# Pairs of projection matmuls from both row halves in two attentions, and a head feed forward of sixteen staggered chains

**Profile.** The page is one execution under the profiler, slowest core; times in us unless marked ns, Lnnn a source line. Parts: engine busy times, 40 slices in busy tenths (PEclk is TensorE's granted clock), DMA queues, the critical chain, the costliest instruction groups (busy, mean ns, idle before and its releaser), DMA issues. The chain is left out here.

```text
span 9334.3 us, 183555 instructions
## 1 busy us (share of the span) xinstructions
PE 7719.5 (83%) x55440; PEld 5388.7 (58%) x55632; DVE 5694.3 (61%) x15119; ACT 4269.9 (46%) x11851; POOL 2647.8 (28%) x3117
## 2 busy tenths in 40 slices
PE   1777999999998999999622999867778888778998
PEld 0455777666666666666422666644445555446776
DVE  1555777655555766776544666677767666454554
ACT  0222444465665766766411888733333333223443
POOL 5111455433332000000133454433332222002222
PEclk9766999999999999999765999988889999668999
DMA  1000000000000000000000000000000000000000
GB/s 29 0 0 0 0 0 0 0 0 0 0 0 13 2 2 2 2 2 3 1 0 0 1 0 0 0 0 0 0 0 0 0 0 0 0 0 0 0 0 18
DMA packets 22560, 18.23 MB, mean 2 GB/s; under 512 B 20784, under 2 KB 20912, under 8 KB 21680
## 3 DMA queue, kind: packets, MB, share of 16 engines
q1 hardware_dynamic: 18096, 13.49, 0.5%
q0 software_dynamic: 4096, 0.27, 0.1%
HBM read 9.55 MB, written 4.19 MB: 1 GB/s over the span
## 5 line engine op out<-in xcount | busy, mean ns | idle before, releaser
L1349 DVE TENSOR_REDUCE negmax<-bank 128x2 f32<-128x512 f32 (+4 forms) x2176 | 1149.8, 575 | 572.5 <-PE bank L1323 393.0
L1408 POOL TENSOR_TENSOR probs<-probs,rden 128x512 f32<-128x512 f32 (+2 forms) x1408 | 1053.1, 774 | 1440.3 <-DVE rden L1358 1161.8
L2509 PEld LDWEIGHTS bank<-weights,f_hidden 128*128 128x128 f32 x10240 | 1243.8, 193 | 297.5 <-DVE f_weighted L2730 147.1
L2509 PE MATMUL bank<-weights,f_hidden 128*128 128x64 f32 x10240 | 1315.7, 276 | 0.0
L1379 ACT ACTIVATE probs<-bank,negmax 128x128 f32<-128x128 f32 (+1 forms) x2560 | 1052.9, 438 | 113.5 <-DVE negmax L1349 111.9
L2485 PE MATMUL bank<-f_xT,weights 64*128 64x512 f32 x3624 | 1007.6, 649 | 109.4 <-DVE f_hidden L2739 59.1
L2567 ACT ACTIVATE f_hidden<-bank,weights 128x512 f32<-128x512 f32 x1032 | 653.4, 684 | 972.1 <-PE bank L2485 972.1
L1332 PEld LDWEIGHTS bank<-weights,probs 128*128 128x128 f32 x6912 | 818.5, 145 | 404.0 <-issue 344.9
L1332 PE MATMUL bank<-weights,probs 128*128 128x128 f32 x6912 | 1008.3, 278 | 29.0 <-POOL probs L1408 27.2
L1396 ACT ACTIVATE probsT<-bank 128x512 f32<-128x512 f32 (+2 forms) x960 | 540.9, 563 | 868.8 <-PE bank L1332 866.3
L221 POOL TENSOR_SCALAR rwork<-mv 128x4 f32<-128x4 f32 x364 | 82.9, 228 | 2876.0 <-DVE mv L197 2813.6
(11 more groups left out here) (335 smaller groups left out, 12961.1 us busy)
## 6 DMA issues: line engine op xcount, KB each, us to landing
out<-h SPq DMA_DIRECT2D x8, 512.0 KB, 6.7
turn_rows<-in_turns,ids POOLq DMA_INDIRECT x128, 2.3
weights<-in_image SPq DMA_DIRECT2D x1, 1296.0 KB, 8.0
weights<-in_image SPq DMA_DIRECT2D x1, 1284.5 KB, 15.0
weights<-in_image SPq DMA_DIRECT2D x1, 1240.0 KB, 8.9
weights<-in_image SPq DMA_DIRECT2D x1, 1189.0 KB, 11.4
masks_in<-in_masks SPq DMA_DIRECT2D x1, 960.0 KB, 4.9
weights<-in_image SPq DMA_DIRECT2D x1, 816.5 KB, 5.4
```

The lines of the kernel that those rows point to most:

```text
L1349: ins = v.tensor_reduce(self.nm[:, t % 4, k, r:r + n], b[:, c:c + n * w].rearrange("p (a b) -> p a b", a=n), AX.X, ALU.max, negate=True)
L1408: ins = p.tensor_tensor(x, x, self.rd[:, s, k, r:r + n].rearrange("p (a b) -> p a b", b=1).to_broadcast([P, n, w]), ALU.mult)
L2509: ins = pe.matmul(bank[:, at:at + C], hT[:, c % R, j * P:(j + 1) * P], self.w2[:, w * C:(w + 1) * C], start=(opens and j == 0 and e == 0) ...
```

**Starting point.**

| | before |
|---|---|
| median of 3 executions | 9331.36 us (9319.24 to 9334.42) |
| profiled execution, its own time | 9336.54 us |
| profiled execution, span | 9334.3 us |
| busy in the span | TensorE 7719.5 us (83%), VectorE 5694.3 (61%), ScalarE 4269.9 (46%), GpSimd 2647.8 (28%) |
| granted TensorE clock, mean | 0.896 of full speed |
| second attention, query projections (L1689): matmul busy time | 134.1 us, 256 instructions |
| head feed forward: first and last VectorE instruction on a chain's tiles start at | 4571.0 and 5116.0 us |
| routed attention: matmul busy time of its projections, L1799 and L1809 | 85.1 and 94.0 us, 128 instructions each |
| routed attention: TensorE at L1799 waited for VectorE to write the rotated keys | 79.6 us, 32 times |

**Task.**

```python
def _L1_attn_ref(x, Wq, bq, Wk, bk, Wv, bv, Wu, bu):
    b, t, e = x.shape
    h = Wq.shape[1] // e
    q = (x @ Wq + bq).reshape(b, t, h, e)
    k = (x @ Wk + bk).reshape(b, t, h, e)
    v = (x @ Wv + bv).reshape(b, t, h, e)
    scores = jnp.einsum('bihe,bjhe->bhij', q, k) / jnp.sqrt(jnp.asarray(e, jnp.float32))
    i = jnp.arange(t)[:, None]
    j = jnp.arange(t)[None, :]
    scores = jnp.where(j >= i, -jnp.inf, scores)
    scores = jnp.where(i == 0, 0.0, scores)
    att = jax.nn.softmax(scores, axis=-1)
    att = jnp.where(i == 0, 0.0, att)
    out = jnp.einsum('bhij,bjhe->bihe', att, v).reshape(b, t, h * e)
    return out @ Wu + bu

def _L1_ffn_ref(x, hl_w, hl_b, wq, wk, wv, gate_w, gate_b, ln_g, ln_b, fc1_w, fc1_b, fc2_w, fc2_b, fnorm_g, fnorm_b, fgate_w):
    B, S, H, NH, NE = (4, 256, 64, 4, 4)
    D = H // NH
    EPS = 1e-08

    def layernorm(x, g, b):
        m = jnp.mean(x, axis=-1, keepdims=True)
        v = jnp.mean((x - m) ** 2, axis=-1, keepdims=True)
        return (x - m) / jnp.sqrt(v + EPS) * g + b
    b, s, h = x.shape
    nh, d, _ = wk.shape
    ne = wq.shape[1]
    sx = jnp.einsum('bsh,ndh->bnsd', x, hl_w) + hl_b[None, :, None, :]
    pad = sx == 0
    ...
    mixed = jnp.einsum('bnsed,bnse->bnsd', out.reshape(b, nh, s, ne, d), gs)
    resid = sx[jnp.arange(nh), jnp.arange(nh)]
    hn = layernorm(mixed + resid, ln_g, ln_b)
    f_n = jnp.transpose(hn, (0, 2, 1, 3)).reshape(b, s, h)
    fx = f_n.reshape(b, s, nh, d)
    pm = fx == 0
    hx = jnp.where(pm, 0.0, fx @ fc1_w.T + fc1_b)
    hx = jax.nn.relu(hx)
    hx = jnp.where(pm, 0.0, hx @ fc2_w.T + fc2_b)
    hx = layernorm(hx + fx, fnorm_g, fnorm_b)
    fout = hx.reshape(b, s, h)
    fg = jax.nn.softmax(fout @ fgate_w.T, axis=-1)
    return (fout.reshape(b, s, nh, d) * fg[..., None]).reshape(b, s, h)

# inside _L2_ffn_ref: the routed block's attention, with rotary embeddings
    h = _rmsnorm(x, ln1_w)
    q = (h @ wq.T).reshape(Bx, Tx, NH, HD).transpose(0, 2, 1, 3)
    k = (h @ wk.T).reshape(Bx, Tx, NKV, HD).transpose(0, 2, 1, 3)
    v = (h @ wv.T).reshape(Bx, Tx, NKV, HD).transpose(0, 2, 1, 3)
    cos, sin = _rope_tables(Tx)
    cos, sin = (cos[None, None], sin[None, None])
    q = q * cos + _rotate_half(q) * sin
    k = k * cos + _rotate_half(k) * sin
    k = jnp.repeat(k, NREP, axis=1)
    v = jnp.repeat(v, NREP, axis=1)
    scores = jnp.einsum('bhtd,bhsd->bhts', q, k) / jnp.sqrt(jnp.float32(HD))
    causal = jnp.tril(jnp.ones((Tx, Tx), dtype=bool))
    scores = jnp.where(causal[None, None], scores, jnp.float32(-1e+30))
    att = jax.nn.softmax(scores, axis=-1)
    y = jnp.einsum('bhts,bhsd->bhtd', att, v).transpose(0, 2, 1, 3).reshape(Bx, Tx, Cx)
    x = x + y @ wo.T
```

**Change tried.**

- `Flow` gets a slot -1 in each step, between the score matmuls and the mask matmuls that close them (the masks become a function of their own).
- Second attention: the normalised input is written twice side by side (`dup=True`), so that its transpose fills all 128 partitions with two copies. Projection weights of 64 rows are laid into the upper and lower partitions, and successive projections take partitions 0 to 63 and 64 to 127 in turn. The two of a pair stand in the same slot, one bank each, and are moved out by the same engine.
- Routed attention: the same, with the plain weights below and the rotated ones above; plain and rotated projection form a pair.
- Head feed forward: the loop is unrolled into 16 chains of 8 tiles. Chain c starts 11 rounds after chain c-1 and takes 44 rounds, so four are under way, each with a set of buffers and two PSUM banks. All engines follow the same table of rounds. The second mask product waits for its operand through the chain's own counter.

```diff
             self.at.setdefault((step % self.N, slot), []).append((*key, -(step // self.N)))
-        self.order = [job for s in range(self.N) for slot in range(3) for job in self.at.get((s, slot), ())]
+        self.order = [job for s in range(self.N) for slot in range(-1, 3) for job in self.at.get((s, slot), ())]
...
-        for b in banks:
+
+    def pe_masks(self, pe, u, t):
+        K, pair = self.K, self.pair(u, t)
+        for b in [K.bank[b] for b in SCORE_BANKS[t % 2]]:
             for c, w, m in pair.masks:
                 ins = pe.matmul(b[:, c:c + w], K.wb[:, 0, :], m, start=False, stop=True, skip_group_check=True)
             ins.then_inc(self.sc.sem, 1)
...
-                for slot in range(3):
+                for slot in range(-1, 3):
                     for job in self.at.get((s, slot), ()):
                         self.tensor_job(pe, job, g, u)
-                    if slot < 2:
+                    if slot == -1 and self.runs(g):
+                        self.pe_masks(pe, u, s)
+                    if 0 <= slot < 2:
                         gg, uu, t = self.back(g, u, s - self.lag)
                         if self.runs(gg):
                             self.pe_turn(pe, gg, uu, t, slot)
...
                 normalise(g, s, -1)
+                for job in self.at.get((s, -1), ()):
+                    self.move_job(v, "vec", job, g, u)
                 if self.runs(g):
...
-    front = Front(K, "ln", (1e-5,))
+    front = Front(K, "ln", (1e-5,), dup=True)
...
-        x = K.xU[:, :]
         flow = [None]
 
+        def half(c):
+            return slice(C * (c % 2), C * (c % 2) + C)
+
         def qjob(u, c):
-            return ("vec", lambda pe, b, g: pe.matmul(b[:, :], K.W("a1_q")[:, c * P:(c + 1) * P], x, start=True, stop=True),
+            return ("vec", lambda pe, b, g: pe.matmul(b[:, :], K.W("a1_q")[half(c), c // 2 * P:(c // 2 + 1) * P], K.xU[half(c), :], start=True, stop=True),
                     lambda v, b, g: v.tensor_scalar(qT[u][:, c, :], b[:, :], K.W("a1_qb")[:, c:c + 1], 0.125, ALU.add, ALU.mult))
 
         def kjob(u, c):
-            return ("act", lambda pe, b, g: pe.matmul(b[:, :], K.W("a1_k")[:, c * P:(c + 1) * P], x, start=True, stop=True),
+            return ("act", lambda pe, b, g: pe.matmul(b[:, :], K.W("a1_k")[half(c), c // 2 * P:(c // 2 + 1) * P], K.xU[half(c), :], start=True, stop=True),
                     lambda a, b, g: a.activation(kT[u][:, c, :], b[:, :], ACT.Identity, bias=K.W("a1_kb")[:, c:c + 1]))
 
         def vjob(u, j):
-            return ("vec", lambda pe, b, g: pe.matmul(b[:, :], K.xU[:, j * P:(j + 1) * P], K.W("a1_v"), start=True, stop=True),
+            return ("vec", lambda pe, b, g: pe.matmul(b[:, :], K.xU[half(j), j * P:(j + 1) * P], K.W("a1_v")[half(j), :], start=True, stop=True),
...
             return v.tensor_tensor(dest, dest, y[:, :, :], ALU.add)
         jobs = {"front": [[("act", None, None)]] * 2,
-                "proj": [[f(u, c) for c in range(M) for f in (qjob, kjob)] for u in range(2)],
+                "proj": [[f(u, 2 * c + n) for c in range(M // 2) for f in (qjob, kjob) for n in range(2)] for u in range(2)],
                 "val": [[vjob(u, j) for j in range(GT)] for u in range(2)],
                 "pv": [[pvjob(u, s, mp) for s in range(2) for mp in range(2)] for u in range(2)],
                 "tail": [[("vec", product, add)]] * 2}
-        place = {("val", 0): (0, 0), ("val", 1): (0, 1), ("val", 2): (0, 2), ("val", 3): (1, 0), ("front", 0): (-5, 2),
-                 ("proj", 0): (-4, 0), ("proj", 1): (-4, 1), ("proj", 2): (-4, 2), ("proj", 3): (-3, 0), ("proj", 4): (-3, 2),
-                 ("proj", 5): (-2, 0), ("proj", 6): (-2, 2), ("proj", 7): (-1, 0),
+        place = {("val", 0): (0, 0), ("val", 1): (0, 0), ("val", 2): (0, 2), ("val", 3): (0, 2), ("front", 0): (-5, 2),
+                 ("proj", 0): (-4, 0), ("proj", 1): (-4, 0), ("proj", 2): (-4, 2), ("proj", 3): (-4, 2), ("proj", 4): (-3, 2),
+                 ("proj", 5): (-3, 2), ("proj", 6): (-2, 2), ("proj", 7): (-2, 2),
                  ("pv", 0): (4, 1), ("pv", 1): (5, 1), ("pv", 2): (7, 1), ("pv", 3): (8, 1), ("tail", 0): (9, 1)}
         strict4 = K.wb[:, 1:5, :].rearrange("p a c -> p (a c)")
         strict = K.wb[:, 1, :]
...
-    front = Front(K, "lnrms", (1e-5, 1e-6), scale=K.W("r2_ln"), kept=x1)
+    front = Front(K, "lnrms", (1e-5, 1e-6), scale=K.W("r2_ln"), kept=x1, dup=True)
...
-            return ("vec", lambda pe, b, g: pe.matmul(b[:, :], K.W(w), K.xU[:, :], start=True, stop=True),
+            return ("vec", lambda pe, b, g: pe.matmul(b[:, :], K.W(w)[0:C, :], K.xU[0:C, :], start=True, stop=True),
                     lambda v, b, g: v.tensor_tensor(pair(t1[:, n, :]), pair(b[:, :]), table(tab), ALU.mult))
 
...
-            return ("vec", lambda pe, b, g: pe.matmul(b[:, :], K.W(w), K.xU[:, :], start=True, stop=True), mv)
+            return ("vec", lambda pe, b, g: pe.matmul(b[:, :], K.W(w)[C:P, :], K.xU[C:P, :], start=True, stop=True), mv)
 
         def proj(u):
             quads = [slice(32 * n, 32 * n + 32) for n in range(H)]
-            return [plain("r2_k", "r2_ck", 0), turned("r2_kp", "r2_sk", [(kT[u][r, n % 2, :], r) for n, r in enumerate(quads)], 0),
-                    plain("r2_q", "r2_cq", 1), turned("r2_qp", "r2_sq", [(qT[u][:, :], slice(0, P))], 1),
-                    ("act", lambda pe, b, g: [pe.matmul(b[:, j * 32:(j + 1) * 32], K.xU[:, j * P:(j + 1) * P], K.W("r2_v"),
+            return [plain("r2_k", "r2_ck", 0), turned("r2_k", "r2_sk", [(kT[u][r, n % 2, :], r) for n, r in enumerate(quads)], 0),
+                    plain("r2_q", "r2_cq", 1), turned("r2_q", "r2_sq", [(qT[u][:, :], slice(0, P))], 1),
+                    ("act", lambda pe, b, g: [pe.matmul(b[:, j * 32:(j + 1) * 32], K.xU[0:C, j * P:(j + 1) * P], K.W("r2_v")[0:C, :],
                                                         start=True, stop=True) for j in range(GT)][-1],
                      lambda a, b, g: a.activation(vt[u][:, :, :, 0:D], b[:, 0:GT * 32].rearrange("p (j h c) -> p j h c", j=GT, h=HK),
...
-        place = {("pv", 0): (4, 2), ("front", 0): (-3, 2), ("proj", 0): (-2, 0), ("proj", 1): (-2, 1), ("pv", 1): (6, 1),
-                 ("proj", 2): (-2, 2), ("proj", 3): (-1, 0), ("proj", 4): (-1, 1), ("tail", 0): (7, 2)}
+        place = {("pv", 0): (4, 2), ("front", 0): (-3, 2), ("proj", 0): (-2, 0), ("proj", 1): (-2, 0), ("pv", 1): (6, 1),
+                 ("proj", 2): (-2, 2), ("proj", 3): (-2, 2), ("proj", 4): (-1, 1), ("tail", 0): (7, 2)}
         causal = K.wb[:, 5, :]
...
-    H, D, FT, U = 4, 16, 8, 2
-    STEPS, N, R = TILES // (FT * U), FT * C, FT * 4
-    streams = range(U)
+    H, D, FT, U = 4, 16, 8, 4
+    CHAINS, N, R = TILES // FT, FT * C, FT * 4
+    LAG, ROUNDS = 11, 44
+    sets = range(U)
     with ExitStack() as ctx:
         def sb(n, s):
-            return [ctx.enter_context(nc.sbuf_tensor(f"ff_{n}{u}", s, F32)) for u in streams]
+            return [ctx.enter_context(nc.sbuf_tensor(f"ff_{n}{u}", s, F32)) for u in sets]
         fx, y, sq, npm = (sb(n, [P, N]) for n in ("fx", "y", "square", "not_zero"))
         fxT, h1, npmT = (sb(n, [P, FT * P]) for n in ("fxT", "hidden", "not_zeroT"))
         mean, var, work, rstd, fg, m = (sb(n, [P, R]) for n in ("mean", "var", "work", "rstd", "gate", "gate_work"))
...
+        def weave(step):
+
+            for now in range((CHAINS - 1) * LAG + ROUNDS):
+                for c in range(CHAINS):
+                    if 0 <= now - c * LAG < ROUNDS:
+                        step(c, now - c * LAG)
+
...
+            def chain(c):
+
+                i, u = c // U, c % U
...
+                def pause(n):
+                    for _ in range(n):
+                        yield
 
                 def norm(t, g, b, k):
                     yield from lk(v.tensor_reduce(mean[u][:, :], r3(t[:, :]), AX.X, ALU.add))
...
                     yield from lk(v.tensor_tensor(sq[u][:, :], t[:, :], t[:, :], ALU.mult))
                     yield from lk(v.tensor_reduce(var[u][:, :], r3(sq[u][:, :]), AX.X, ALU.add))
                     v.tensor_scalar(var[u][:, :], var[u][:, :], 1.0 / D, None, ALU.mult).then_inc(st[u].sem, 1)
-                    yield
+                    yield from pause(3)
                     v.wait_ge(rs[u].sem, rs[u].after(i, k))
                     yield from lk(v.tensor_tensor(r3(t[:, :]), r3(t[:, :]), over(rstd[u][:, :], D), ALU.mult))
                     yield from lk(v.tensor_tensor(r3(t[:, :]), r3(t[:, :]), row16(g), ALU.mult))
...
                 yield from norm(fx[u], "f1_lg", "f1_lb", 1)
-                v.tensor_tensor(r3(fx[u][:, :]), r3(fx[u][:, :]), row16("f1_lb"), ALU.add).then_inc(fr[u].sem, 1)
+                v.tensor_tensor(r3(fx[u][:, :]), r3(fx[u][:, :]), row16("f1_lb"), ALU.add).then_inc(nd[u].sem, 1)
                 yield
-                v.wait_ge(fr[u].sem, fr[u].after(i, 1))
+                v.wait_ge(nd[u].sem, nd[u].after(i, 1))
```

(144 more changed lines are left out.)

43 lines of the change are left out of this document (4 added, 39 removed).

**Estimate beforehand.** TensorE was taken to bound the second attention, VectorE's work and waits the head feed forward, and both engines the routed attention. Savings of 145 + 215 + 30 = 390 us gave 8941 us, range 8850 to 9050.

**After the run.** The kernel now needs 2.5% less time.

| | before | after |
|---|---|---|
| median | 9330.51 us (4 runs of the comparison) | 9093.38 us (9090.61 to 9106.28, 4 runs) |
| ratio | | 0.9751, 95% interval 0.9734 to 0.9767 |
| profiled execution, span | 9334.3 us | 9088.7 us |
| busy | TensorE 7719.5, VectorE 5694.3 us | TensorE 7706.3, VectorE 5677.3 us |
| granted TensorE clock, mean | 0.896 | 0.893 |

A forecast was written before the change was run, and what follows sets the result against it.

The forecast's parts named there:

- three terms: Predicted savings: second attention 145 us, head feed forward 215 us, routed attention 30 us.
- The head feed forward, forecast 215 us: Head feed forward: from 546 us to about 330 us with four staggered chains, 215 us less.
- The work term: Head feed forward: VectorE needs about 252 us of work for 16 chains.
- four staggered chains would hide most of what VectorE waits for: Head feed forward: staggering hides most VectorE idling for reciprocal deviations (90 us per norm) and lockstep steps; about 330 us remain.
- The second attention, forecast 145 us: Second attention, limited by TensorE: pairing saves 189 us, 45 us are taken back, 145 us counted.
- The mechanism: Second attention: projections with 64-row weights in both array halves run side by side, cutting 402 us to about 213 us.
- The price of a pair: Second attention: paired instructions priced like the mixture's alternating matmuls, 0.28 us each for 512 columns.
- the price of a single projection: Second attention: 0.52 us for an instruction, from about 134 us for each of three kinds, 402 us in all.
- the give-back: Second attention: 1.4 us per group, 45 us in all, taken off the 189 us saving.
- The reason that the prediction gave for its give-back: Second attention: both job banks fill together and one engine empties them, two moves of about 0.7 us behind the maxima.
- The routed attention, forecast 30 us: Routed attention: pairing removes about 85 us of matmul time, but only 30 us counted because TensorE still waits.
- this wait stays: Routed attention: TensorE still waits 79.6 us for the rotated keys, as both orders do.

**Why the prediction was wrong: the direction held, two of the three terms were too large.**

The kernel went from 9330.5 to 9093.4 us, 237 us less, where 390 us were forecast (8941 us, range 8850 to 9050). The direction and the order of the stages were right; the size was not. Two terms of the sum missed by a similar amount: the head feed forward gave 139 us of 215, and the second attention 60 us of 145. The main cause in the first is that VectorE, which serves all chains in one fixed order, still stood 106 us waiting for GpSimd's power. In the second, a projection was priced too high and the pairs paid for shared banks and for changes between whole and half rows. With the old head feed forward put back the kernel took 9217.7 us: by the ratios of the runs 126 us of the gain come from the head feed forward and about 106 us from the two attentions.

**The head feed forward, forecast 215 us, measured 139 us in the trace.** (By the run with the old one put back it is 126 us; the other 13 us are mostly the routed attention, which in that run's trace took 844 us for 855 with the same code.) The work term was right: 252 us of VectorE were forecast for 16 chains, 249 measured. The failing step was that four staggered chains would hide most of what VectorE waits for. The forecast left 78 us over the work: 25 us between instructions, 35 us to fill and drain, and so 18 us of stalls on GpSimd. From the first to the last VectorE instruction the stage took 407 us, 158 over the work. Gaps between instructions came to under 2 us, waits for TensorE and ScalarE to 50 us, and waits for GpSimd's reciprocal deviations to 106 us, against the 18.

One power on 128x32 takes 5.5 us on GpSimd, and VectorE uses the result three rounds after it has handed over the variance. In these rounds VectorE found about 3 us of work of other chains. It serves all chains in one fixed order, so it stood still for the rest, although other chains had work further on in the order. With the power replaced by a multiplication, which leaves out the inversion, the stage fell from 419 to 358 us and the kernel to 9027.3 us. So GpSimd's latency is worth 61 of the 76 us by which the stage missed its forecast, the largest single cost. It is not all that was left over: 42 of the 106 us went to waits for TensorE's small products (84.8 us, before that 42.5), which run in this thin stage at a mean granted clock of 0.57 to 0.60, near the lower level of 1.2 GHz.

Two chains also ask GpSimd within 2.6 us in every period, and this was my first explanation. It fell short: with chains started 14 rounds apart instead of 11 the requests lay over 10 us apart, but the waits for GpSimd only fell from 106 to 81 us, those for TensorE rose from 42.5 to 96.7 us, and the kernel was slower (ratio to the kernel before 0.9787 for 0.9751). With the wider start 3.1 chains are under way instead of 4, and the stage's granted clock fell from 0.60 to 0.53. How the loss divides between fewer chains and slower products was not measured.

**The second attention, forecast 145 us, measured 60 us.** The mechanism was right: paired projections from the two halves of the rows run side by side. In half rows but one at a time, the same projections made the kernel take 9226.2 us, and the stage 1220 us for 1087 with pairs. The price of a pair was right too: 1.11 us by the forecast, 1.06 to 1.18 measured. Three other sizes were off.

First the price of a single projection. It was taken as busy time over count, 0.52 us for an instruction, 1.05 for a projection. The starts in the trace show 0.86 to 0.96 us from a projection to the next instruction; the end of the one lies under the start of the next, and the busy time of a line counts it as its own. The Trainium skill, TensorE: Matmul & The Clock Gate, section Step-by-step: what each phase is for, says the same, that the drain of one matmul overlaps the fill of the next; the trace agrees, with 1.02 us of duration for 0.87 us of advance. The 12 projections of a group form six pairs. At 1.07 us for a pair they save about 12 x 0.9 - 6 x 1.07 = 4.4 us a group, or 140 us in 32 groups, not 189.

Then the give-back, the 45 us that the prediction took off for waits on the two banks. A group shortened from 35.41 to 33.47 us, by 1.94 us or 62 us in 32 groups, so about 78 us were given back. Two of the six pairs did not run side by side as wanted. The second query pair took 1.74 us instead of 1.07, since one of its two banks was still held for the output product; the second value pair took 1.4 us (2.48 us with the scores behind it, less their 1.07). Together this is 1.0 us a group, 32 us. TensorE also waited 0.73 us in each group for the value product behind the first query pair, of which the kernel before had about 0.45 at the same place (1.34 us from the projection to the value product, for 0.87).

Third, a cost that the prediction did not have: half-row matmuls among whole-row ones. A single one advances TensorE by 1.05 us instead of 0.86, and the transposes ahead of it take 0.59 us to the next start for 0.43. The scores and the mixtures paid it before too, but the projections did not. The weight loads show where it arises. Behind a whole-row projection the first weights of the transposes were loaded 0.43 us ahead of their matmul; behind a half-row one load and matmul start together, whether the projections are paired or single. The Trainium skill, TensorEngine Tiling (Array Packing), section Key Properties, says that a change of tiling mode drains TensorE, while different tiles can work in parallel. The numbers fit both: a single half-row projection takes as long as a pair, and whole rows are cheaper than a single half.

The reason that the prediction gave for its give-back was half right. The first query pair's bank is emptied behind the maxima, and in each group the value product starts 0.50 us after that first move has ended. But that one engine makes two moves in a row cost nothing that could be measured: with a query and a key projection as a pair, emptied by VectorE and ScalarE, the kernel took 9096.2 us and a group the same 33.47 us. And the wait ahead of the value product moved instead of going when the first query pair was put ahead of the masks and maxima (9103.0 us, 33.53 us a group). What the waits have in common is the banks that the jobs share: two for the input's transposes, projections, values and output product alike, and a pair takes both. No run gave the jobs another bank, so what that would bring is open. How the remaining 46 us of the give-back split was not measured singly. Counted by starts, the projections of a group take 5.0 us less than before, while transposes with the wait behind them take 7.4 us for 5.8 and scores with masks 9.7 us for 8.3.

**The routed attention, forecast 30 us, measured 31.5 us.** The pairs run side by side here as well: TensorE's time in these projections fell from 179 to 96 us, close to the 85 us less that were forecast. TensorE waited 79.6 us for the rotated keys before and 66.5 us after, as the prediction had said that this wait stays. But TensorE's busy time in the stage fell only from 617 to 611 us, since other matmuls took longer (the transposes of the probabilities 327 ns each for 289) at a granted clock of 0.77 for 0.82; this loss the prediction did not count. How the rest of the 31.5 us came about was not followed up. Since the stage varies by up to 23 us between runs of the same code, that the sum came out at 31.5 us is in part luck.

**What to carry to other kernels.**

Price a matmul by the distance between starts, not by busy time over count: the tail of a lone one is hidden by its neighbour already. Pair half-row matmuls only where two of them really start together, with both banks free, since a single half between whole rows costs more than a whole one. Where the profile names a releaser that changes from group to group, compare the distances from each candidate's end over many groups: the one at a constant distance is the cause. Where one engine serves several chains in a fixed order, compare each foreign latency (here 5.5 us) with the work that lies between request and use (here 3 us), and not with the average load of the engines; a further chain helps only by the work that it puts into this gap.

**What the runs showed of the hardware.**

A half-row matmul of 512 columns alone between whole-row ones advanced TensorE by 1.05 us for its two instructions, against 0.86 us for a whole-row one with the same columns, and two of them in different halves together by 1.06 to 1.18 us. Behind a whole-row projection the weights of whole-row transposes were loaded 0.43 us ahead, behind a half-row one not at all. The mean granted clock of the head feed forward did not rise when the same products were packed closer: 0.60 in 557 us of stage before, 0.60 in 419 us after, 0.57 in 358 us without the power, and 0.53 in 449 us with the wider start. The mean over a stage also covers the time in which TensorE stands still. Weighted by the time in which matmuls ran, the granted clock was 0.77 before, 0.62 after, 0.58 without the power and 0.51 with the wider start, and TensorE's busy time for the same products was 154, 191, 205 and 228 us.
